# Query norms moved into the exponential's scale, probability sums from a column of ones, and the value product in four steps per sequence

## What was changed

Queries are no longer scaled by their norms. R turns them as soon as their halves are joined; the inverse norms of the two query pieces go to a buffer of their own, a new step M on DVE multiplies the row maxima by them (128x4 elements, 32 times), and the exponential takes them as its per-row scale. The exponential no longer accumulates its row sum: each head's values get a 65th column of ones, so that the value product also gives the sum, and the reciprocal (B) reads it from PSUM. V, B and the turning of the results run per bank of four heads (32 of each instead of 16), the turned probabilities are kept per bank (6 buffers), and wo's rows are loaded in another order, in four transfers per layer. DVE writes the ones at the start, and ACT waits for them. The four orders are new throughout: on POOL there are 12 scalings and 18 joins where there were 21 and 9, on DVE 4 and 14 where there were 11 and 23, and PE has 82 unread products where it had 71, three behind each of the first two folds among them.

```diff
--- before.py
+++ after.py
...
 PE_TEXT = """
...
-ROWS.0.0.0.0.4 R.0.0.1.0.3 R.0.0.0.0.1 Q.1.0.1.0.2 S.0.1.0.0.16 R.0.0.2.0.3 WARM.0.0.0.0.4 R.0.0.3.0.4 T.0.1.0.0.3
-S.0.1.1.0.26 T.0.1.1.0.4 FOLD.0.0.0.0.0 V.0.1.0.0.1 T.0.1.2.0.3 R.1.0.0.0.4 R.1.0.1.0.6 T.0.1.3.0.2 V.0.1.0.2.0
...
+VAL.0.0.0.0.1 R.0.0.1.0.6 VAL.1.0.1.0.4 FOLD.0.0.0.0.1 WARM.0.0.0.0.3 R.0.0.0.0.0 FOLD.0.0.1.0.6 WARM.0.0.0.0.3
...
@@ -296,7 +311,8 @@
     if kind == "V":
         return (PE, ACTE, PE, DVE) if is_full(ph) else (PE, DVE, PE, ACTE)
     if kind == "Q":
-        return (PE, ACTE, DVE, DVE, DVE if step[1:] in JOINED_ON_DVE else POOL, POOL, DVE if step[1:] in SCALED_ON_DVE else POOL)
+        on = (PE, ACTE, DVE, DVE, DVE if step[1:] in JOINED_ON_DVE else POOL, POOL)
+        return on + (DVE if step[1:] in SCALED_ON_DVE else POOL,) if n % 2 else on
     return PARTS_ON[kind]
 
 
...
@@ -493,7 +528,7 @@
 
 BANK_OF, BANK_BEFORE = banks_taken()
 PROBS_OF, PROBS_BEFORE = turns(PE_ORDER, lambda x, part: x[0] == "S" and not is_full(x[2]), unit_of, UNITS_KEPT)
-TURNED_OF, TURNED_BEFORE = turns(PE_ORDER, lambda x, part: x[0] == "T" and part == 0, unit_of, TURNED_KEPT)
+TURNED_OF, TURNED_BEFORE = turns(PE_ORDER, lambda x, part: x[0] == "T" and part == 0, lambda x: x, TURNED_KEPT)
 ROPE_OF, ROPE_BEFORE = turns(PE_ORDER, lambda x, part: x[0] == "Q", lambda x: x, ROPES)
 SQUARES_OF, SQUARES_BEFORE = turns(ACT_ORDER, lambda x, part: x[0] == "Q", lambda x: x, SQUARES)
 SET_OF, SET_BEFORE = turns(PE_ORDER, lambda x, part: x[0] in BACK, lambda x: x[1:3], SETS)
...
@@ -501,10 +536,13 @@
 MAXES_OF, _ = turns(PE_ORDER, lambda x, part: x[0] == "S" and is_full(x[2]), lambda x: x[1:3], MAXES)
 SPACED_OF, SPACED_BEFORE = turns(DVE_ORDER, lambda x, part: x[0] == "MT" and part == 0, lambda x: x, SPACED)
 EXPS_OF, EXPS_BEFORE = turns(PE_ORDER, lambda x, part: x[0] == "E", lambda x: unit_of(banks_scored(x)[1]), EXPS_KEPT)
+NORMS_OF, NORMS_BEFORE = turns(POOL_ORDER, lambda x, part: x[0] == "Q" and part == NORMS and x[3] % 2 == 0, lambda x: x[1:3],
+                               NORMS_KEPT)
+INVERSE_OF, INVERSE_BEFORE = turns(DVE_ORDER, lambda x, part: x[0] == "B", lambda x: x, BANKS)
 VALUES_OF, VALUES_BEFORE = turns(ACT_ORDER, lambda x, part: x[0] == "VALF", lambda x: x, VALUES_FULL)
 PLAIN_OF, PLAIN_BEFORE = {}, {}
 for slots, before in (turns(DVE_ORDER, lambda x, part: x[0] == "V" and part == 1, lambda x: x, PLAIN),
-                      turns(ACT_ORDER, lambda x, part: x[0] == "V" and part == 1, lambda x: x, PLAIN)):
+                      turns(ACT_ORDER, lambda x, part: x[0] == "V" and part == 1, lambda x: x, PLAIN_FULL)):
     PLAIN_OF.update(slots)
     PLAIN_BEFORE.update(before)
 
...
@@ -852,6 +894,12 @@
             of_heads = raw_wf[:, w].rearrange("p (j c o d) -> p j c o d", c=CHUNKS, o=1, d=FULL_D)[:, :, c].to_broadcast(
                 [P, P // PAD_D, len(PARTS), FULL_D])
             return of_heads, high, low
+
+        def norms_at(piece):
+            return query_norms[:, NORMS_OF[piece[1:3]], piece[3] // 2]
+
+        def heads_with_sums(x):
+            return x.rearrange("p (h d) -> p h d", d=SUM_D)
 
         def rope_halves(u):
 
...
@@ -911,7 +959,11 @@
                         sp.dma_start(raw_wf[:, m], a[w]).then_inc(wf_loaded, 16)
                 elif group in ("out_first", "out_second"):
                     l, full = int(group == "out_second"), HID // P
-                    sp.dma_start(wo[:, l], a["L0_ffn_wo"][l].rearrange("(c p) n -> p c n", p=P)).then_inc(w_loaded[l], 16)
+                    of_heads = a["L0_ffn_wo"][l].rearrange("(j g o d) n -> g o d j n", g=2, o=2, d=LOCAL_D)
+                    for g in range(2):
+                        for odd in range(2):
+                            sp.dma_start(wo[HALF * g:HALF * (g + 1), l, 2 * odd:2 * odd + 2],
+                                         of_heads[g, odd]).then_inc(w_loaded[l], 16)
                     sp.dma_start(w2[:, l, 0:full], a["L0_ffn_w2"][l, 0:full * P].rearrange(
                         "(c p) n -> p c n", p=P)).then_inc(w_loaded[l], 16)
                     sp.dma_start(w2[0:HID_ROWS[-1], l, full], a["L0_ffn_w2"][l, full * P:HID]).then_inc(w_loaded[l], 16)
...
@@ -976,7 +1028,12 @@
                 pool.wait_ge(sems["squares_summed"], count("squares_summed", step))
                 nc.gpsimd.tensor_scalar(sums[:, u], sums[:, u], NORM_FLOOR * NORM_FLOOR, None, ALU.max).then_inc(sems["pool_step"], 1)
                 pool.wait_ge(sems["pool_step"], count("pool_step", step))
-                nc.gpsimd.tensor_tensor(sums[:, u], sums[:, u], neg_half[:], ALU.pow).then_inc(sems["norms_ready"], 1)
+                dst, before = sums[:, u], NORMS_BEFORE.get(step[1:3])
+                if step[3] % 2 == 0:
+                    dst = norms_at(step)
+                    if before is not None:
+                        pool.wait_ge(sems["probs_ready"], later("probs_ready", [("X", before[0], before[1] + 1, k) for k in range(UNIT)]))
+                nc.gpsimd.tensor_tensor(dst, sums[:, u], neg_half[:], ALU.pow).then_inc(sems["norms_ready"], 1)
 
             def rope_join(step):
                 u = ROPE_OF[step]
...
@@ -1099,16 +1156,16 @@
             def exp_scores(step):
                 _, s, ph, k = step
                 u, bank = PROBS_OF[unit_of(step)], banks[BANK_OF[step]]
-                act.wait_ge(sems["max_ready"], count("max_ready", step))
+                act.wait_ge(sems["max_scaled"], count("max_scaled", maxima_scaled(step)))
+                norms = norms_at(queries_of(step))
                 before = PROBS_BEFORE[unit_of(step)]
                 if before is not None:
 
                     act.wait_ge(sems["probs_turned"], later("probs_turned", turned_for(before)))
-                    act.wait_ge(sems["inverses_ready"], count("inverses_ready", inverses_of(before)))
 
                 for n, row in enumerate(blocks_of(k)):
                     last = nc.scalar.activation(probs[:, u, row], bank[:, P * n:P * (n + 1)], ACT.Exp,
-                                                bias=neg_max[:, u, row:row + 1], accum_out=prob_sum[:, u, row:row + 1])
+                                                bias=neg_max[:, u, row:row + 1], scale=norms[:, row:row + 1])
                     if n % 2:
                         last.then_inc(sems["probs_ready"], 1)
 
...
@@ -1121,21 +1178,21 @@
                     act.wait_ge(sems["heads_summed"], count("heads_summed", sums_of(before)))
                 wide, last = exps_at(unit)
                 if k % 3 == 0:
-                    dst, src = last, bank[:].rearrange("p (h x) -> p h x", h=UNIT)
+                    dst, src = last, bank[:].rearrange("p (h b d) -> p h b d", h=UNIT, d=LOCAL_D)
                 else:
                     c = 2 * (k % 3) - 2
-                    dst, src = wide[:, c:c + 2], bank[:].rearrange("p (h x) -> p h x", h=2)
+                    dst, src = wide[:, c:c + 2], bank[:].rearrange("p (h b d) -> p h b d", h=2, d=LOCAL_D)
+                if k // 3 % 2 == 0:
+                    dst, src = [x.rearrange("p h b d -> p (h b) d") for x in (dst, src)]
                 nc.scalar.activation(dst, src, ACT.Exp).then_inc(sems["exps_ready"], 1)
 
             def copy_turned(step):
                 _, s, ph, k = step
-                u, bank = TURNED_OF[unit_of(step)], banks[BANK_OF[step]]
+                bank, before = banks[BANK_OF[step]], TURNED_BEFORE[step]
                 act.wait_ge(sems["probs_turned"], count("probs_turned", step))
-                before = TURNED_BEFORE[unit_of(step)]
                 if before is not None:
-                    act.wait_ge(sems["heads_summed"], count("heads_summed", sums_of(before)))
-                dst = turned[:, u].rearrange("p (c k x) -> p c k x", k=2, x=P)[:, :, k % 2]
-                nc.scalar.activation(dst, bank[:].rearrange("p (c x) -> p c x", x=P), ACT.Copy).then_inc(sems["turned_copied"], 1)
+                    act.wait_ge(sems["heads_summed"], count("heads_summed", summed_from(before)))
+                nc.scalar.activation(turned[:, TURNED_OF[step]], bank[:], ACT.Copy).then_inc(sems["turned_copied"], 1)
 
             def copy_heads(step):
                 s, ph, m = step[1:]
...
@@ -1147,8 +1204,9 @@
                     nc.scalar.activation(plain_full[:, PLAIN_OF[step]], bank[:, 0:T], ACT.Copy).then_inc(sems["heads_plain"], 1)
                 else:
                     act.wait_ge(sems["heads_turned"], count("heads_turned", step))
-                    nc.scalar.activation(o_t[set_of(step)][:, :, P * m:P * (m + 1)], bank[:].rearrange("p (c q) -> p c q", c=CHUNKS),
-                                         ACT.Copy).then_inc(sems["heads_copied"], 1)
+                    t, c0 = m // 2, 2 * (m % 2)
+                    nc.scalar.activation(o_t[set_of(step)][:, c0:c0 + 2, P * t:P * (t + 1)],
+                                         bank[:, 0:2 * P].rearrange("p (c q) -> p c q", c=2), ACT.Copy).then_inc(sems["heads_copied"], 1)
 
```

(119 more changed lines are left out.)

259 lines of the change are left out of this document (144 added, 115 removed).

## The computation

```python
def local_attention_layer(x, wqkv, qs, ksc, wo, ...):     # WINDOW 64, HEADS 8, DIM_HEAD 64
    q, k, v = jnp.split(shift_token(x) @ wqkv, 3, axis=-1)
    q = l2norm(q) * qs
    k = l2norm(k) * ksc
    q, k = rotary_xpos(q, k)
    # each window of 64 queries sees its own and the previous window of keys
    sim = jnp.einsum('bhwid,bhwjd->bhwij', bq * 8.0, bk)
    attn = jax.nn.softmax(jnp.where(mask, -jnp.finfo(sim.dtype).max, sim), axis=-1)
    o = jnp.einsum('bhwij,bhwjd->bhwid', attn, bv)
    x = x + o @ wo
    ...                                                   # gated MLP follows
x = x + 0.5 * local(layernorm(x))                         # 2 layers
x = x + full_attention(layernorm(x))                      # 16 heads of 8
x = x + 0.5 * local(layernorm(x))                         # the same 2 layers
```

## The kernel as it stood

| | before |
|---|---|
| median of 3 runs (range), us | 248.62 (248.23 to 249.39) |
| the profiled execution, its own time / span of its slowest core, us | 248.48 / 246.4 |
| spans of the eight cores, us | 244.9 to 246.4 |
| granted TensorE clock of the cores | 0.997 to 1.000 |
| busy: PE, DVE, ACT, POOL | 93%, 80%, 73%, 52% |
| chain that ended last, by engine | PE 41%, DVE 24%, POOL 17%, issue 8%, ACT 5%, DMA 2% |
| chain, by line | POOL sums L979 10%, DVE parts L1425 7%, POOL parts L992 5%, ACT probs L1110 3% |
| unread products, L1799 | 71, busy 25.0 us of PE's 229.6 |

### One profiled run, no edit

The page is one execution under the profiler, slowest core; times in us unless marked ns, Lnnn a source line. Parts: engine busy times, 40 slices in busy tenths (PEclk is TensorE's granted clock), DMA queues, the critical chain, the costliest instruction groups (busy, mean ns, idle before and its releaser), DMA issues.

```text
span 246.4 us, 6767 instructions; the slowest of 8 cores (244.9 to 246.4 us)
## 1 busy us (share of the span) xinstructions
PE 229.6 (93%) x2502; PEld 172.8 (70%) x2502; DVE 196.1 (80%) x443; ACT 180.2 (73%) x535; POOL 127.4 (52%) x149
## 2 busy tenths in 40 slices
PE   6998899999999998989999999999899989989994
PEld 2465799987567886865656556777689756779872
DVE  6999897869999556799976669998556899974473
ACT  7759899968799894541945494899895549999531
POOL 7899993419979670202000148889010699961010
PEclk9999999999999999999999999999999999999998
DMA  5809600002000200000000000200200020020001
GB/s 124 219 0 251 177 6 3 3 0 64 4 0 3 68 0 3 0 1 3 0 3 3 1 3 0 67 1 11 58 3 0 1 64 4 3 67 0 3 1 43
DMA packets 6695, 7.77 MB, mean 32 GB/s; under 512 B 844, under 2 KB 4360, under 8 KB 6664
## 3 DMA queue, kind: packets, MB, share of 16 engines
q1 hardware_dynamic: 6664, 7.36, 11.8%
HBM read 3.94 MB, written 0.26 MB: 17 GB/s over the span
## 4 chain that ended last, share of the span: by engine, by line
PE 41%; DVE 24%; POOL 17%; issue 8%; ACT 5%; DMA 2%; POOLq 0%; SPq 0%; ACTq 0%; DVEq 0%
POOL sums L979 10%; DVE parts L1425 7%; PE bank L1723 5%; POOL parts L992 5%; PE bank L1522 4%; PE bank L1766 3%; PE bank L1675 3%; PE bank L1625 3%; DVE neg_full L1306 3%; PE bank L1580 3%; ACT probs L1110 3%; PE bank L1600 3%; PE bank L1644 3%; DVE sums L1433 2%; PE bank L1793 2%
## 5 line engine op out<-in xcount | busy, mean ns | idle before, releaser
L979 POOL TENSOR_TENSOR sums<-sums,neg_half 128x8 f32<-128x8 f32 x32 | 57.1, 1784 | 2.7
L971 POOL TENSOR_TENSOR rstd<-rstd,neg_half 128x2 f32<-128x2 f32 x14 | 9.8, 701 | 92.2 <-DVE rstd L1375 92.1
L1110 ACT ACTIVATE probs<-bank,neg_max 128x128 f32<-128x128 f32 x128 | 45.5, 393 | 0.2
L1425 DVE TENSOR_TENSOR parts<-bank,rope 128x1024 f32<-128x1024 f32 x32 | 38.5, 1214 | 0.4 <-ACT squares L1183 0.3
L1110 ACT ACTIVATION_READ_ACCUMULATOR probs<-bank,neg_max 128x1 f32 x128 | 29.7, 233 | 0.0
L1799 PE MATMUL unread<-zeros 128*128 128x512 bf16 x71 | 25.0, 417 | 2.0 <-POOL ident L960 2.0
L1306 DVE TENSOR_REDUCE neg_max<-bank 128x4 f32<-128x512 f32 x32 | 21.2, 678 | 4.9 <-PE bank L1600 4.8
L1183 ACT ACTIVATE squares<-bank 128x512 f32<-128x512 f32 x32 | 19.0, 609 | 7.5 <-PE bank L1526 7.5
L1793 PE MATMUL bank<-ident,parts 128*128 128x128 f32 x128 | 19.3, 277 | 5.0 <-POOL parts L992 4.1
L992 POOL TENSOR_TENSOR parts<-parts,sums 128x512 f32<-128x512 f32 x21 | 21.8, 1042 | 3.2 <-DVE parts L1438 2.2
L1433 DVE TENSOR_REDUCE sums<-squares 128x8 f32<-128x512 f32 x32 | 21.3, 674 | 1.6 <-ACT squares L1183 1.4
(11 more groups left out here) (174 smaller groups left out, 591.5 us busy)
## 6 DMA issues: line engine op xcount, KB each, us to landing
between<-val SPq DMA_DIRECT2D x24, 128.0 KB, 2.3
raw_qkv<-in_L_ffn_wqkv_dram SPq DMA_DIRECT2D x3, 256.0 KB, 5.1
raw_qkv<-in_L_ffn_wqkv_dram SPq DMA_DIRECT2D x1, 768.0 KB, 7.7
raw_w<-in_L_ffn_w_dram SPq DMA_DIRECT2D x2, 341.0 KB, 3.6
wo<-in_L_ffn_wo_dram SPq DMA_DIRECT2D x2, 256.0 KB
x_sb<-in_L_attn_x_dram SPq DMA_DIRECT2D x2, 128.0 KB, 3.4
rope<-in_rope_dram SPq DMA_DIRECT2D x1, 256.0 KB, 4.5
w<-in_L_ffn_w_dram SPq DMA_DIRECT2D x2, 128.0 KB
```

The lines of the kernel that those rows point to most:

```text
L979: nc.gpsimd.tensor_tensor(sums[:, u], sums[:, u], neg_half[:], ALU.pow).then_inc(sems["norms_ready"], 1)
L1110: last = nc.scalar.activation(probs[:, u, row], bank[:, P * n:P * (n + 1)], ACT.Exp, bias=neg_max[:, u, row:row + 1], accum_out=prob_sum[: ...
L1425: nc.vector.tensor_tensor(parts[:, u].rearrange("p o (h d) -> p o h d", d=LOCAL_D), bank[:].rearrange("p (o h d) -> p o h d", o=1, d=LOCAL ...
```

## A guess before measuring

The way of query or key pieces to their scores, late in phase 8 POOL alone, was taken as the bound before windowed attention. Terms -5.5 + 2.5 - 2 + 1.5 + 0.5 = -3 us, plus some more: 244.8 us, between 239.5 and 248.8.

## Timing with the edit

Change in run time: +0.96%.

| | before | after |
|---|---|---|
| median, us (fastest of 5) | 249.19 (248.23) | 251.09 (250.74) |
| ratio to before, 95% interval | | 1.0096, 1.0065 to 1.0126 |
| spans of the eight cores, us | 244.9 to 246.4 | 247.9 to 249.0 |
| chain: PE, ACT, DVE, POOL | 41%, 5%, 24%, 17% | 47%, 24%, 11%, 6% |

Executions in which the cores of one die had a lower granted clock (259.46 us at 0.88 for the kernel before) are left out of all ratios, intervals and spans here, but the median of five for the kernel before still holds one of 265.58 us.

A forecast was written before the change was run, and what follows sets the result against it.

The forecast's parts named there:

- a freer ACT: Beyond the summed terms, some more gain was expected from ACT with less to do and shorter POOL runs before the stages.
- the opening: At the start of the kernel: eleven more unread products and the ones may cost 0.5 us.
- without reads ACT gains 0.1 us per exponential: Windowed attention on ACT: 12 us over 128 exponentials, 7.4 us of exponentials on the chain, 2 us gained.
- The scalings of the queries: POOL, before each windowed attention: scalings are 12 us of the chain, half for queries, so about 5.5 us go.
- joins moved there: Nine more joins on POOL at 1.28 us each, two counted on the chain, 2.5 us back.
- The inverse roots: On POOL: all 32 stay, those of the queries now behind the keys' and before M; no gain counted.
- M: Tiny DVE operation between maximum and exponential: perhaps 0.2 us with hand-over at eight chain places, 1.5 us added.
- The finer value product: Finer V and B steps: smaller waits for TensorE and WO, more DVE instructions, taken as even.
- The strongest way to the other side: POOL stays the limit in phases 0, 2, 6, 8 through costlier joins: 250.5 us; chance of slower overall 0.13.

## Looking back

### Why the prediction was wrong

The prediction was 244.8 us, 3.8 us under the 248.62 us then known for the kernel before: 3 us by its sum, the rest for a freer ACT. The kernel took 251.09 us against 249.19. Two steps failed: the exponential was taken to become cheaper and did not, and the opening was taken to cost 0.5 us and cost 2.8.

**The main cause: the exponential's scale from a tile costs what the removed read cost.** The prediction said that without reads ACT gains 0.1 us per exponential, 12 us over 128, and took 2 us of it as lying on the chain. It priced the read that goes and gave the operand that comes, the query norms as a per-row scale, the price of nothing. With bias from a tile and a constant scale, 128x128 exponentials follow each other every 0.249 us; with the query norms as a scale from a tile every 0.343 us; with a constant scale and the accumulator read every 0.34 us. The change traded one for the other, and ACT's busy time went from 180.2 to 181.7 us. With a constant in place of the norms, and nothing else altered, the changed kernel took 242.18 us, 8.9 us less. With a constant and the read put back it took 250.76 us, so 8.6 us come from the spacing and not from a dependency on the norms: 128 times 0.094 us is 12.0 us of ACT, and its busy time differs by 11.3 us. The Trainium skill, "ScalarE: Activation LUTs", section "What ACT_TABLE_LOAD costs", says that each `[128,1]` pointer operand of an ACTIVATE adds about 93 ns; the traces agree, with 343 - 249 = 94 ns.

**The size of that term was off as well.** It was taken as 2 us by the share that exponentials had on the chain of before (3%). In the old order that was somewhat high: with the read taken off alone, the old kernel took 247.89 us against 248.72, 0.8 us less. In the new order the same work of ACT is worth 8.6 us, because the exponentials have become the chain: their share rose from 3% to 14%, and TensorE's transposes of the probabilities (L1701) wait 8.8 us in weight loads for them where before (L1625) it was 2.0 us. A share of the chain before prices a cost in the order before only. The four cases side by side, in us:

| | an exponential every 0.34 us | every 0.25 us |
|---|---|---|
| the kernel before | 248.7 | 247.9 |
| the changed kernel | 251.1 (scale from a tile), 250.8 (constant and read) | 242.2 |

```profile
PEld bank L1625 <- ACT probs L1110: 2.0, 8, 0.3
PEld bank L1701 <- ACT probs L1167: 8.8, 21, 0.8
PE bank L1701 <- ACT probs L1167: 3.8, 15, 0.5
```

The first line is of the waits of the kernel before, the others of the changed kernel (total us, times, longest); with the constant scale the second is 2.3 us.

**The scalings of the queries: the path was right, the gain did not come.** The prediction took 5.5 us off the chain for the scalings of queries on POOL and gave 2.5 back for joins moved there. POOL's share of the chain did fall, from 17% to 6%, and where POOL's pieces had made up some 24 of the 26 us before 219.8 us, the chain of the changed kernel has none of them. Added up over the rows of the chain, scalings on POOL went from 12.4 to 1.0 us and joins from 2.5 to 3.8. The inverse roots, which the prediction left standing, went from 25.7 to 4.6 us, as a query is now turned without waiting for its root. But with exponentials at the old spacing none of this shortened the kernel: from the first exponential to the last state update 207.9 us pass before and 207.8 after, because ACT took the chain over. The rest of the change alone (constant scale, read put back) is 2.1 us slower than the kernel before (250.76 against 248.70), where the other terms of the sum came to 1 us faster; without read and tile scale it is 6.5 us faster (242.18 against 248.72). How this splits between the scalings, the finer value product and the new orders was not tried.

**M, the ones and the finer steps.** M, the new scaling of the maxima on DVE, was priced at 1.5 us on the chain; four of its 32 instructions lie there, with 1.4 us. It takes 230 ns on average against the 190 ns assumed, and only one wait of ACT for it is on record, 0.8 us. The ones cost DVE 0.12 us at the start, and the first squares start no later than before (9.9 against 10.1 us). The finer value product was taken as even; no run shows it alone.

**The opening was all but left out of the sum.** The changed kernel's first exponential starts 2.8 us later and its first state update 3.9 us later than before. The prediction gave 0.5 us to the eleven more unread products and the ones. The loss is there before M or an exponential has run: the first scores start at 24.0 us where before they started at 21.2 us (medians of the eight cores). Two folds of weights (1.09 us of the chain each) and 1.26 us of unread products now stand on TensorE ahead of them. With these six unread products dropped alone the first exponential came 1.1 us earlier and the median span of a core fell from 248.4 to 247.2 us, while the median time fell by 0.45 us only. With the folds themselves moved behind the first scores as well, the scores started at 22.7 us, but the kernel took 254.6 us or more: that move made ACT wait 2.7 us ahead of the first exponential and put weight roundings between its exponentials. The rest of the opening's loss stays open: the orders of all engines changed at once, and the changed kernel computes the second tile's scores first, which wait for all four turned pieces, where before the first scores waited for two.

**The strongest way to the other side was named wrongly.** It was that POOL stays the limit because of the joins it takes over, 250.5 us. The time came out near that, but by luck: POOL is 6% of the chain, and the limit moved to ACT.

### What to carry to other kernels

Before a reduction is taken off an instruction by giving it another operand, price the operand as well: on ACT a per-row scale from a tile and an accumulator read each put about 94 ns between 128x128 instructions, and one was bought with the other here. Measure the distance between starts in a stream of instructions, and do not count instructions: 112 fewer on ACT left its busy time as it was. When a change takes one engine off the chain, ask which engine inherits it in the new order, and price there each tenth of a microsecond that the inheritor repeats 128 times. Here cheaper exponentials alone gained 0.8 us and the rest of the change alone lost 2.1 us, but both together gained 6.5 us.

### What the runs showed of the hardware

- Exponentials of 128x128 from PSUM, bias from a tile: one every 0.249 us with a constant scale, every 0.343 us with a scale from a tile, every 0.34 us with a constant scale and an accumulator read. In the kernel before it is 0.25 us without either and 2.91 us for eight with a scale from a tile. Both extras cost the same to within the trace's resolution. The shortest single exponential takes 348 ns with the constant and 441 ns with the scale from a tile.
- The busy time of the reads on the page (29.7 us for 128) is not what they cost. Taking them away lowered ACT's busy time by 10.3 us in the kernel before (180.2 to 169.9) and 11.3 us in the changed order (181.6 to 170.3), about the 128 x 0.094 = 12.0 us of the spacing, since each read overlaps the exponential behind it (a read from 66.46 us for 0.19 us, the next exponential from 66.56).
- Value products with 65 columns in place of 64 take the same 225 ns each in the trace (225 before, 225 and 226 after); 32 of them take 1.08 us on the chain in both kernels. The ends of these products are modelled in the trace, so the second figure is the firmer one.
